# Per-engine step orders from a timetable with lags, in a fused Mamba-2 and ternary-FFN kernel

## The diff under test

PLAN stays nearly as it is and becomes the source of a timetable. A clock runs over the plan and adds each step's length on TensorE. Each engine then sorts the steps by that time plus a lag of its own for that kind of step, with one table of lags for tile 0 (LAG0) and one for the others (LAG). The step "mix" is split into xp, conv, silu, tr, dt_first, dt_second and dec, and "rms" on ScalarE into the sum of squares (rms) and the scaling (rms_scale), so that the parts can be moved one by one. PSUM banks are now dealt out in TensorE's order. A few waits are added that the old common order gave for nothing. The instructions themselves, their sizes and buffers stay the same.

```diff
+        def parts(t, n):
+            out = [("fresh", t)] if n == 0 and t % 2 == 0 else []
+            if n < CT:
+                out.append(("xp", t, n))
+            if 0 <= n - 1 < CT:
+                out.append(("conv", t, n - 1))
+            if 0 <= n - 2 < CT:
+                out.append(("silu", t, n - 2))
+            if n >= 3 and block[n - 3] != XT + 1:
+                out.append(("tr", t, n - 3))
+            return out + ([("dt_first", t)] if n == 6 else []) + ([("dt_second", t)] if n == 7 else []) + (
+                [("dec", t)] if n == 9 else [])
...
-                plan += [("y_chunk", t, c, 1), ("rms", t, c)]
+                plan += [("y_chunk", t, c, 1), ("rms", t, c), ("rms_scale", t, c)]
...
+        LENGTH = dict(xp=2.6, tr=0.5, dt_first=0.9, dec=0.2, up=3.45, down=3.45, ffn_last=3.45, gate=2.6, cb=0.2, decay=1.75,
+                      y_state=1.75, new_state=1.75, y_chunk=1.75, turn_y=0.9, project=5.2, turn_x1=0.45)
+        LAG = {
+            "PE": dict(decay=-2.5, down=-0.6, dt_first=-0.9, gate=0.1, new_state=-0.3, tr=-1.4, turn_y=0.5, up=0.1,
+                       y_state=-1.4),
+            "DVE": dict(cb=1.8, decay=-0.6, dt_second=5.9, new_state=2.1, project=1.1, scale_z=-7.0, turn_x1=-0.1,
+                        turn_y=0.9, u_scale=-2.5, u_split=-0.1, xdt=-0.9, y_chunk=1.1, y_state=-2.1),
+            "ACT": dict(conv=3.3, decay=-0.9, ffn_store=2.1, gate=1.4, rms=-1.4, rms_scale=1.8, turn_y=0.2,
+                        u_split=-0.9, x1_norm=-0.8, xp=0.7),
+            "POOL": dict(ffn_last=2.0, new_state=-0.4, project=6.7, rms=-0.8, xs=6.5),
+            "SP": dict(),
+        }
+        LAG0 = {
+            "PE": dict(cb=0.2, decay=-1.7, dt_first=-7.7, new_state=-0.8, turn_x1=0.7, u_scale=4.1, y_chunk=0.2,
+                       y_state=-4.0),
+            "DVE": dict(decay=-0.2, dt_first=-0.1, project=4.4, turn_y=-1.4, u_split=-0.3,
+                        xdt=-2.3, y_chunk=-0.8, y_state=-0.6),
+            "ACT": dict(decay=-0.7, dt_first=0.5, turn_y=0.4, u_split=-3.6, x1_norm=-4.1, xp=0.7),
+            "POOL": dict(new_state=-4.5, project=2.0, rms=0.9, xs=0.8),
+            "SP": dict(),
+        }
+        LATER = ("up", "up_end", "down", "ffn_last", "ffn_store", "ffw", "inw", "outw")
+        due, clock = [], 0.0
+        for step in PLAN:
+            for part in parts(*step[1:]) if step[0] == "mix" else [step]:
+                due.append((clock, part))
+                clock += LENGTH.get(part[0], 0.0)
+
+        def order(engine, does=None):
+            def key(entry):
+                time, step = entry
+                lag = LAG0 if len(step) > 1 and step[1] == 0 and step[0] not in LATER else LAG
+                return time + lag[engine].get(step[0], 0.0)
+            return [step for _, step in sorted(due, key=key) if does is None or step[0] in does]
...
-        for what, *a in PLAN:
+        for what, *a in order("PE"):
...
-                then(v.tensor_tensor(q2, s_, s_, ALU.mult))
+                v.tensor_tensor(q2, s_, s_, ALU.mult).then_inc(sem["dt_q"], 1)
 
             def dt_second(t):
+                ve.wait_ge(sem["dt_q"], t + 1)
...
+                ve.wait_ge(sem["a16_done"], t + 1)
                 ve.wait_ge(sem["yc_full"], 2 * k)
                 v.tensor_tensor(heads(xdt, H), heads(xtok[:, c, :], H),
...
-            for what, *at_ in PLAN:
-                if what in does:
-                    does[what](*at_)
+            for what, *at_ in order("DVE", does):
+                does[what](*at_)
...
                     accum_out=ss).then_inc(sem["y_ss"], 1)
+
+            def rms_scale(t, c):
+                k = NC * t + c
                 se.wait_ge(sem["rms_r"], k + 1)
-                act(y, y, ACT.Copy, scale=r).then_inc(sem["y_norm"], 1)
+                act(y, y, ACT.Copy, scale=st[:, t % 2, c, 1:2]).then_inc(sem["y_norm"], 1)
```

More of the change, by code:

```diff
@@ L196, in build @@
             L_exp y_ss y_norm yT_hi x1_norm x1T_hi ff_tanh hid_hi out_norm
-            v_step u_max u_spread u_all w_spread w_all u_su u_comb u_lo x_scale win_lo z_scale half out_scale wout_lo ffn_round ffn_ready
+            v_step u_max u_spread u_all w_spread w_all u_su u_comb u_lo x_scale win_lo z_scale half out_scale dt_q wout_lo ffn_round ffn_ready
             small_done halo_new conv silu dt_raw dt_low a16_done dldt_done cb_mask xdt_done z_silu L_done y_off
@@ L385, in build @@
                    **{("ffw", m, W_PIECES): ("ffn", m) for m in range(3)}}
-        sum_of = {key: n for n, key in enumerate(sums_at[step] for step in PLAN if step in sums_at)}
+        sum_of = {key: n for n, key in enumerate(sums_at[step] for step in order("PE") if step in sums_at)}
         holders = {id(psM): [], id(psF): []}
@@ L415, in build @@
                     hold(psM, "wsum", sum_of["ffn", a[0]])
[L416 to L425, removed]
+            elif what == "xp":
+                hold(psM, "xp", *a)
+            elif what == "tr":
+                hold(psM, "tr", a[0], turned.index(a[1]))
+            elif what == "dt_first":
+                hold(psM, "dtp", a[0])
+            elif what == "dec":
+                hold(psM, "dec", a[0])
             elif what == "cb":
@@ L505, in ffw @@
                     weight_sum(("ffn", m))
[L507 to L537, removed]
@@ new lines, in xp, with tr @@
+            def xp(t, n):
+                ct = block[n]
+                pe.wait_ge(sem["u_hi"], 2 * t + 2)
+                pe.wait_ge(sem["u_lo"], 2 * t + 2)
+                pe.wait_ge(sem["win_hi"], piece_of[ct] + 1)
+                pe.wait_ge(sem["win_lo"], piece_of[ct] + 1)
+                bank = take("xp", t, n)
+                project(bank[:, :], DI + ct * P, 0, T, P, True).then_inc(sem["xp_full"], 1)
+            def tr(t, m):
+                j = turned.index(m)
+                pe.wait_ge(sem["consts"], 1)
+                pe.wait_ge(sem["silu"], CT * t + m + 1)
+                bank = take("tr", t, j)
+                src = BT[:, :] if j == 0 else acc[:, m % 4, :]
+                for c in range(NC):
+                    i = nc.tensor.transpose(bank[:, c * P:(c + 1) * P], src[:, c * P:(c + 1) * P], ident[:, :])
+                i.then_inc(sem["tr_full"], 1)
@@ new lines, in dt_first, with dec_ @@
+            def dt_first(t):
+                pe.wait_ge(sem["win_hi"], piece_of["dt"] + 1)
+                pe.wait_ge(sem["win_lo"], piece_of["dt"] + 1)
+                pe.wait_ge(sem["u_hi"], 2 * t + 2)
+                pe.wait_ge(sem["u_lo"], 2 * t + 2)
+                bank = take("dtp", t)
+                for c in range(NC):
+                    i = project(bank[:, c * H:(c + 1) * H], DI + CD, c * P, P, H, False)
+                i.then_inc(sem["dtp_full"], 1)
+            def dec_(t):
+                pe.wait_ge(sem["a16_done"], t + 1)
+                bank = take("dec", t)
+                for i, w in enumerate((tri_le, tri_gt, ones)):
+                    ins = mm(bank[:, i * NC * H:(i + 1) * NC * H], w[:, :], dts[:, 7, :], start=True, stop=True)
+                ins.then_inc(sem["dec_full"], 1)
@@ L640, in ffn_last @@
                 down(t, 1, c)
-            does = dict(setup=setup, inw=inw, outw=outw, ffw=ffw, u_scale=u_scale, mix=mix, cb=cb_, gate=gate,
-                        decay=decay, y_state=y_state, new_state=new_state, y_chunk=y_chunk, turn_y=turn_y, project=project_out, turn_x1=turn_x1, up=up, down=down,
-                        ffn_last=ffn_last)
-            for what, *at_ in PLAN:
-                if what in does:
-                    does[what](*at_)
+            does = dict(setup=setup, inw=inw, outw=outw, ffw=ffw, u_scale=u_scale, xp=xp, tr=tr, dt_first=dt_first,
+                        dec=dec_, cb=cb_, gate=gate, decay=decay, y_state=y_state, new_state=new_state, y_chunk=y_chunk,
+                        turn_y=turn_y, project=project_out, turn_x1=turn_x1, up=up, down=down, ffn_last=ffn_last)
+            for what, *at_ in order("PE", does):
+                does[what](*at_)
         def vector_program():
@@ L778, in scale_z @@
                 ve.wait_ge(sem["z_scale"], 1)
+                ve.wait_ge(sem["u_su"], t + 1)
                 v.tensor_scalar(half, uall, Z_INV, 0.5 / U_TOP, ALU.mult, ALU.mult).then_inc(sem["half"], 1)
@@ L818, in dt_second @@
                 v.tensor_tensor(a16[:, 1, :], low, a16[:, 0, :], ALU.subtract).then_inc(sem["a16_done"], 1)
[L820 to L859, removed]
@@ new lines, in conv @@
+            def conv(t, m):
+                g, ct, s, r = CT * t, block[m], m % 2, m % 4
+                if m == 0:
+                    ve.wait_ge(sem["fresh"], t // 2 + 1)
+                    ve.wait_ge(sem["y_skip"], 2 * n_seen(NC * t))
+                    ve.wait_ge(sem["dk_full"], 4 * NC * t)
+                    ve.wait_ge(sem["ns_full"], 2 * n_kept(NC * t))
+                ve.wait_ge(sem["conv"], g + m - 1)
+                ve.wait_ge(sem["halo_new"], g - CT + m + 1)
```

(105 more changed lines are left out.)

33 lines of the change are left out of this document (removed).

## The computation

```python
zxbcdt = u @ W_in.T                                  # 512 -> 1024 (z) + 1280 (xBC) + 16 (dt)
xBC = silu(sum(xpad[:, w:w+l] * conv_w[:, w] for w in range(4)) + conv_b)
dt = softplus(dt + dt_bias)
dA_cs = cumsum(dt * A, within a chunk)
L = exp(where(mask, dA_cs_i - dA_cs_j, -inf))
y_diag = einsum((C @ B.T) * L * dt, x)               # inside a chunk
S = S * chunk_decay + states                         # scan over chunks
y = y_diag + C @ S_prev * exp(dA_cs) + D * x
yg = y * silu(z);  yg = yg * rsqrt(mean(yg * yg) + eps) * norm_w
x1 = layernorm(u + yg @ W_out.T)
hid = silu(x1 @ q(W_up).T) * (x1 @ q(W_gate).T)      # 512 -> 2048, q: ternary
out = layernorm(x1 + hid @ q(W_down).T)
```

## Where the time went without the edit

| what | us |
|---|---|
| measured, median of 3 (lowest to highest) | 1825.27 (1824.93 to 1827.1) |
| the profiled execution's own time | 1824.23 |
| its span in the profile | 1823.0 |
| TensorE (PE) busy | 1644.4 (90% of the span) |
| VectorE (DVE) busy | 1231.3 (68%) |
| ScalarE (ACT) busy | 723.4 (40%) |
| GpSimd (POOL) busy | 601.2 (33%) |
| mean granted clock of TensorE | 0.956 of full speed |

### Profiler output for the unedited kernel

One profiled execution on the slowest core, in us unless ns is written; L12 is line 12 of the kernel. 1 busy time (PEld: TensorE's weight loads), 2 busy tenths in 40 slices (PEclk: granted clock), 3 DMA queues, 4 the chain that ended last, 5 costly groups with the idle time before them and its releaser, 6 DMA issues.

```text
span 1823.0 us, 22108 instructions
## 1 busy us (share of the span) xinstructions
PE 1644.4 (90%) x8268; PEld 853.6 (47%) x8268; DVE 1231.3 (68%) x2018; ACT 723.4 (40%) x1131; POOL 601.2 (33%) x548
## 2 busy tenths in 40 slices
PE   4458779999999989999899999999999998999898
PEld 1234434455444544455445544445544544455443
DVE  5875647677757777577767667576775777666544
ACT  4764534333533245223533345333543235333322
POOL 2134500375014630265103650247203560056400
PEclk9767779999999999999999999999999999989999
DMA  6122100001000010000000010000100000000000
GB/s 244 47 104 99 35 6 1 1 19 45 7 1 13 18 41 1 1 18 22 31 1 6 24 35 7 1 12 18 41 1 1 18 24 7 1 1 24 12 1 23
DMA packets 23562, 46.07 MB, mean 25 GB/s; under 512 B 5536, under 2 KB 6048, under 8 KB 22432
## 3 DMA queue, kind: packets, MB, share of 16 engines
q1 hardware_dynamic: 23456, 44.66, 7.2%
HBM read 36.26 MB, written 8.39 MB: 24 GB/s over the span
## 4 chain that ended last, share of the span: by engine, by line
PE 48%; DVE 24%; issue 8%; ACT 8%; POOL 6%; DVEq 0%; POOLq 0%; ACTq 0%
PE psF L626 21%; PE psM L474 9%; PE psF L635 7%; DVE work L891 4%; DVE work L836 3%; PE psF L607 2%; PE psM L586 2%; POOL S L1304 2%; DVE work L924 2%; DVE work L882 2%; ACT work L1169 2%; PE psF L560 2%; PE psM L607 1%; DVE work L929 1%; DVE st L944 1%
## 5 line engine op out<-in xcount | busy, mean ns | idle before, releaser
L1275 POOL TENSOR_TENSOR work<-a,tri_le 128x1024 f16<-128x1024 f16 x128 | 257.9, 2038 | 599.9 <-PE psM L523 542.2
L626 PE MATMUL psF<-x1T,Wup 128*128 128x512 f16 x1024 | 243.6, 381 | 13.1 <-DVE work L973 11.7
L626 PE MATMUL psF<-x1T,Wgate 128*128 128x512 f16 x1024 | 241.9, 379 | 0.0
L474 PE MATMUL psM<-uTs,Win 128*128 128x512 f16 x960 | 227.2, 391 | 5.9 <-DVE Win L729 2.7
L635 PE MATMUL psF<-Wdown,hid 128*128 128x512 fp8e4 x1024 | 229.2, 379 | 0.4 <-DVE hid L983 0.4
L983 DVE TENSOR_TENSOR hid<-work,hid 128x512 f16<-128x512 f32 x128 | 110.4, 862 | 139.3 <-ACT hid L1202 139.3
L474 PE MATMUL psM<-Win,uTs 128*128 128x512 f16 (+1 forms) x1152 | 203.1, 326 | 0.1
L836 DVE SCALAR_TENSOR_TENSOR work<-work,cw 128x512 f32<-128x512 f32 x240 | 182.1, 759 | 5.9 <-issue 0.2
L1211 ACT ACTIVATE work<-psF,wsc 128x512 f32<-128x512 f32 x128 | 87.3, 687 | 206.7 <-PE psF L626 198.2
L626 PEld LDWEIGHTS psF<-x1T,Wup 128*128 128x128 fp8e4 x1024 | 100.0, 98 | 128.2 <-DVE work L973 14.7
L626 PEld LDWEIGHTS psF<-x1T,Wgate 128*128 128x128 fp8e4 x1024 | 100.2, 98 | 121.1 <-issue 0.5
(11 more groups left out here) (180 smaller groups left out, 2349.0 us busy)
## 6 DMA issues: line engine op xcount, KB each, us to landing
uTf<-in_uT SPq DMA_DIRECT2D x8, 1024.0 KB, 5.5
res<-in_u SPq DMA_DIRECT2D x32, 256.0 KB, 2.7
out_y<-x SPq DMA_DIRECT2D x32, 256.0 KB, 2.0
hid<-in_W_inT SPq DMA_DIRECT2D x4, 512.0 KB, 8.5
work<-in_W_inT SPq DMA_DIRECT2D x1, 2048.0 KB, 9.3
fst<-in_W_upT SPq DMA_DIRECT2D x2, 1024.0 KB, 12.2
hid<-in_W_upT SPq DMA_DIRECT2D x2, 1024.0 KB, 5.7
fst<-in_W_gateT SPq DMA_DIRECT2D x2, 1024.0 KB, 4.9
```

What stands on the lines that cost most here:

```text
L474: i = mm(bank, w if channels_out else x, x if channels_out else w, start=(kd == 0 and wi == ui), stop=(kd == KD - 1 and wi == 1))
L626: ins = mm(bank[:, :], Wm[:, kd, e * P:(e + 1) * P], x1T[:, i, kd, :], start=(kd == 0 and i == 0), stop=(kd == KD - 1 and i == 1))
L1275: i = g.tensor_tensor(am[:, 2 * grp + part, :].rearrange("p (h i) -> p h i", h=HG), av.unsqueeze(2).broadcast_to([P, HG, P]), tri_le16[:, ...
```

## Timing with the edit

The kernel now needs 3.3% less time.

The changed kernel takes 1766.34 us (median of 4, 1765.16 to 1767.22) beside 1825.1 us of the kernel before in the same series: a ratio of 0.9673, 95% interval 0.9661 to 0.9686.

What follows compares the result with a forecast made beforehand. The prediction took TensorE to bound the kernel, with only its idle time to win. Its terms summed as 1825 - 15 - 6 - 8 + 5 = 1801 us, in a range of 1778 to 1828 us.

Steps and rivals of the forecast that it cites:

- the first one: TensorE, 250 to 1000 us aside, from 500 to 1000 us: only idle time, 20.7 us or 4%, can be won.
- 15 of TensorE's 28.4 us of waits for the scaled y come back: TensorE's turn of y, steady state: about 15 of 28.4 us back, with u_scale 2.5 us and sum of squares 1.4 us earlier.
- Half of TensorE's 11.7 us of waits for VectorE's FFN product come back: FFN's up matmuls on TensorE: 6 of 11.7 us back, with dt_second 5.9 us later on VectorE.
- 8 us from the start: TensorE from 120 to 250 us: 8 of 33.7 us idle time back, denser work perhaps only in part at clock 0.75.
- TensorE's order hardly moves: TensorE: lags mostly shorter than the steps between; chiefly the decay comes up to the gate; no separate size.
- New waits take back 5 us: Whole kernel: new waits from steps moved too late take back an estimated 5 us.
- The strongest contrary way: Later GpSimd and ScalarE steps cost each of 32 chunks a net half microsecond: about 1841 us; slower had chance 0.15.

## Looking back

### Why the prediction was wrong

It said faster, and the kernel was faster, but it forecast 1801 us (1778 to 1828) and 1766.34 us were measured. The step that failed is the first one, that the change can only win idle time of TensorE: busy time fell by 22 us as well, and it stood in the sum at nothing. Idle time alone fell by 35 us, which would have given some 1790 us, inside the range.

**The main cause of the outcome** is the order in which ScalarE, VectorE and GpSimd, none of which bounds the kernel, run their steps: they no longer hold work that others need behind a wait of their own. With all lags at zero and the split kept, the kernel took 1826.46 us, so the gain is order alone. With only ScalarE reordered it took 1792.65 us: 33 us. The other 26 us are VectorE's and GpSimd's orders together: with both put back the changed kernel took 1792.85 us, but 1772.47 and 1769.22 us with one of them put back. The largest single part found is on ScalarE: with only its sum of squares and its scaling of y put back next to each other, the changed kernel took 1786.39 us, 20 us more. The timelines show how. Before, ScalarE sums the squares of y, sits idle for 0.94 us until GpSimd has made the scale, scales y, and only then runs the next gate's tanh, which VectorE awaits:

```profile
608.99 1.06 ACT L1169 ACTIVATE work<-work 128x1024 f16<-128x1024 f32 x1 [4.98 <-DVE work L929]
...
611.08 1.15 ACT L1172 ACTIVATE work<-work,st 128x1024 f32<-128x1024 f32 x1 [0.94 <-POOL st L1320]
...
612.13 0.67 ACT L1149 ACTIVATE work<-psM,sc 128x512 f32<-128x512 f32 x1
612.83 0.69 DVE L873 SCALAR_TENSOR_TENSOR work<-work,psM 128x512 f32<-128x512 f32 x1 [3.68 <-ACT work L1149]
```

After, the same chunk has the tanh in the gap, and VectorE goes on 1.76 us after the start of the squares in place of 3.84 us:

```profile
590.65 1.06 ACT L1222 ACTIVATE work<-work 128x1024 f16<-128x1024 f32 x1 [3.15 <-DVE work L980]
...
591.71 0.67 ACT L1202 ACTIVATE work<-psM,sc 128x512 f32<-128x512 f32 x1
592.41 0.69 DVE L923 SCALAR_TENSOR_TENSOR work<-work,psM 128x512 f32<-128x512 f32 x1 [1.79 <-ACT work L1202]
...
593.31 1.15 ACT L1228 ACTIVATE work<-work,st 128x1024 f32<-128x1024 f32 x1 [0.93 <-POOL st L1375]
```

The second part is GpSimd's decay of the state S, which no longer stands behind the layer norm's scalars, and VectorE's addition to S, which no longer waits for it ahead of the additions to y. In the kernel before, VectorE waited 32.5 us for that decay (from 250 to 1600 us); with either engine's order put back it waited about 10 us, with both 32.6 us, and in the changed kernel the wait doesn't show. TensorE's short waits for the scaled y in chunks 1 and 2, 7.5 us before, are gone whenever at least one of the two orders is the new one, and are there (11.1 us) with only ScalarE reordered.

Point by point:

- *The change removes no instruction, so it can only win idle time.* This step failed, and it took the time out of the range. Of 57.5 us of span, 22.3 us are TensorE's busy time (1644.4 to 1622.1 us) for the same matmuls. In tiles 2 to 6 it is 15 us, and about 10 of them (0.06 x 110.1 + 0.12 x 29.1) are clock: before, chunk 1 had a granted clock of 0.94 over 27.5 us in four of these tiles and of 0.88 over 29.1 us in one, and after, 1.00 over 25.0 us in all five. The lower of the two levels, 1.2 GHz, came in tile 2 after TensorE had waited 0.94 us for the turn of x1 and had run matmuls of 64 columns; at that level twelve projection matmuls took 4.17 us, and 2.75 us in the kernel after:

```profile
602.75 0.63 PE L616 MATMUL psM<-ident,x 128*128 128x128 f32 x4 [0.94 <-DVE S L913]
603.26 2.05 PE L586 MATMUL psM<-work 128*128 128x64 f32 x16
...
605.63 4.17 PE L474 MATMUL psM<-Win,uTs 128*128 128x512 f16 x12
```

The amount of idle time in a chunk doesn't settle whether this happens. These are chunk 1 of tile 3 in the kernel before, and then with only ScalarE reordered (start and end, length, busy time of TensorE, its weight loads, VectorE, ScalarE and GpSimd, and the granted clock):

```profile
808.20:835.80 27.60, 26.57 (x130) 15.11 (x129) 19.76 (x31) 8.70 (x14) 18.72 (x17) 0.94 0.06 20
797.00:823.20 26.20, 24.80 (x130) 13.99 (x129) 19.81 (x30) 8.71 (x14) 19.72 (x17) 1.00 0.07 21
```

The second has 1.4 us idle, the first 1.0 us, and yet the second is the one without a dip. The Trainium skill, "TensorE: Matmul & The Clock Gate", section "Part 1: The HAM clock gate", has it that the array's default is the throttled clock and that activity releases it. The trace agrees in that the lower level of tile 2 came behind the wait of 0.94 us (1.00 from 600 to 605 us, 0.50 from 606 to 608 us); which waits bring it in a nearly busy kernel no run here shows. The Trainium skill, "Trainium Kernel Development and Optimization", section "Performance Expectations", warns that matmul busy time is a poor measure of distance to the limit, because matmuls are pipelined. Here the trace agrees: 90% busy left 22 us to be won inside the busy time.
- *15 of TensorE's 28.4 us of waits for the scaled y come back, through the earlier reduction for the next tile's scale, the earlier sum of squares and the scaling apart from it.* The size was two thirds right, the reason not. From 250 us to the last stage the two rows sum to 12.1 + 5.9 = 18.0 us after, so 10 us came back. But the reduction of 2.28 us is still ahead of the first addition to y in chunk 0, and in the tile looked at TensorE waits 1.70 us there, against 1.41 before; the six long waits of chunk 0 sum to 12.1 us, 12.2 before. The sum of squares changed its place nowhere in the steady tiles. The short waits in chunks 1 and 2 went (7.5 us) and those in chunk 3 fell from 8.7 to 5.9 us. Those in chunks 1 and 2 went with the order around the state S and not with ScalarE's: with only ScalarE reordered no part of them came back, and with the squares and the scaling put back together they stayed away.
- *Half of TensorE's 11.7 us of waits for VectorE's FFN product come back, because dt's chain of small steps moves away on VectorE.* The direction was right and the size a little small: 2.2 us are left, 9.5 us came back. The cause was only half named. With VectorE in plan order, so with dt's chain in its old place, these waits were 7.9 us; with the convolution's tanh alone put back on ScalarE they were 11.3 us, and the kernel took 1775.97 us. Both moves are needed.
- *8 us from the start, of TensorE's 33.7 us of idle time from 120 to 250 us.* In that stretch 29.4 us are idle after, and 3.4 us of the gain came by the end of tile 0. Tile 1, of which only the first 6 us lie in the stretch that was counted, gave 10.9 us, 3 us more than a steady tile. So the term was over twice too large as far as tile 0 goes; most of the gain repeats in each tile.
- *TensorE's order hardly moves, save the decay, which comes up to the gate.* The first half held, the second didn't: in the steady tiles the lag of -2.5 us leaves the decay behind the gate. TensorE's lags brought nothing that shows (1792.65 us without them and 1792.85 us with them, the other engines being equal).
- *New waits take back 5 us.* The size was near. The largest row that grew is the turn of x1, which waits 9.9 us in 15 short waits for its layer norm; it replaces 5.6 us of waits for S and 0.6 us for the norm, so the net cost is 3.7 us.
- *What was left out.* The sum took only the longest of TensorE's own rows. Its smaller ones, at nothing in the sum, gave back another 12 us from 250 us to the last stage: the output projection for the split of y (5.7 to 1.1 us), the matmuls of y for S (3.2 us to none), the new state for x (4.2 to 1.8 us) and the turn of B (4.0 to 1.7 us). These rows were, in the kernel before:

```profile
PE psF L607 <- DVE work L939: 5.7, 7, 1.1
...
PE psM L578 <- DVE x L953: 4.2, 3, 1.4
...
PE psM L523 <- DVE BT L851: 4.0, 6, 0.7
PE psM L586 <- DVE S L913: 3.2, 8, 1.0
```

And VectorE's wait for GpSimd's decay of S, 36.8 us from 250 to 1780 us, was in the list of waits of before and not in the sum. The two orders that this wait links carried 26 of the 59 us.

The strongest contrary way, that later steps on in-order engines hold up each chunk for half a microsecond more than is gained, didn't happen: the lag of xs changes no place in the steady tiles, and in tile 2 chunks 1 and 2 became 2.5 and 1.1 us shorter.

What stays open: how the 22 us of busy time divide between the clock and the modelled ends of matmuls. The mean clock of the two profiled executions accounts for 18 us of lost time, but dips also move from order to order, and from run to run the mean clock moves. Chunk 2 of tile 2, at a clock of 1.00 both times, became 0.5 us shorter in busy time too (24.73 to 24.24 us), and no run shows why. It also wasn't tried to move the next gate's tanh alone, with all other orders as before; the 20 us are what it cost to put it back, and a part of them may be a mismatch with VectorE's new order, as TensorE then had 4.9 us of waits for VectorE's CB mask that neither kernel has.

### What to carry to other kernels

Where engines work in order through one common list, look on each of them for the instruction that waits in the middle of a step (squares, a round trip to another engine, scaling), and put ready work that others await into that gap. The waits of the engine that bounds the kernel are short (7.5 us in chunks 1 and 2 here); what causes them is to be read in rows one or two engines away, where the wait was 32.5 us. Reorderings of different engines are not additive: undoing one of two cost 3 and 6 us, undoing both 26, so a move must be tested both alone and taken out, and the one that seems worthless may be the stand-in of another. And a change of order can move or remove stretches at the lower clock, so that a forecast which counts idle time alone has no term for a part of the gain; its size could not be read off the idle time here.

### What the runs showed of the hardware that was not expected

- A chunk (chunk 1 of tile 2) that lost 0.5 us of idle time became 2.5 us shorter (27.5 to 25.0 us), its granted clock going from 0.94 to 1.00. With all lags at zero, in nearly the order of before, that chunk had 1.2 us idle, more than the 1.0 us of before, and a clock of 1.00, and took 26.1 us; a dip sat in chunk 0 instead (47.3 in place of 45.9 us), and the kernel's time was the same within 0.1%.
- ScalarE's final layer norm of the tile before, which waits for GpSimd and stood ahead of the decay's exponentials, cost nothing when put back (1766.25 us) and brought only 4 us when moved alone (1821.09 us), though it is 112.2 us of ScalarE's waiting in the kernel before (from 250 to 1780 us). A long wait on an engine that is busy for 40% says nothing by itself.
